# Block-diagonal attention operands filled by DMA copies, with the 32 tokens of a quadrant side by side

**Trace summary.** The page is one execution under the profiler, slowest core; times in us unless marked ns, Lnnn a source line. Parts: engine busy times, 40 slices in busy tenths (PEclk is TensorE's granted clock), DMA queues, the critical chain, the costliest instruction groups (busy, mean ns, idle before and its releaser), DMA issues.

```text
span 2823.4 us, 50067 instructions
## 1 busy us (share of the span) xinstructions
PE 2538.1 (90%) x21104; PEld 1333.3 (47%) x21104; DVE 2233.1 (79%) x2820; ACT 798.2 (28%) x903; POOL 612.6 (22%) x485
## 2 busy tenths in 40 slices
PE   1469999999999999999999999999999999999995
PEld 0135545445544545454454545554454554445553
DVE  6878888787878878787887778878777887878775
ACT  4632323222222222232323222222223232222321
POOL 3331312222122222212222131222213122221200
PEclk9789999999999999999999999999999999999997
DMA  4200000000000000000000000000000000000000
GB/s 200 99 4 19 19 19 11 19 19 9 19 19 19 11 9 26 12 19 19 19 11 9 26 11 19 11 19 19 9 27 11 19 11 19 19 9 19 16 9 16
DMA packets 20933, 63.42 MB, mean 22 GB/s; under 512 B 2817, under 2 KB 11137, under 8 KB 19585
## 3 DMA queue, kind: packets, MB, share of 16 engines
q1 hardware_dynamic: 18432, 51.89, 4.9%
q0 software_dynamic: 2304, 8.39, 0.9%
HBM read 32.75 MB, written 27.53 MB: 21 GB/s over the span
## 4 chain that ended last, share of the span: by engine, by line
DVE 42%; PE 36%; issue 14%; ACT 7%; POOL 1%; DVEq 0%; DMA 0%; POOLq 0%; ACTq 0%
PE pj L881 23%; DVE area L512 17%; DVE area L500 5%; PE ps_s L924 4%; PE ps_c L941 4%; DVE area L493 2%; DVE area L662 2%; DVE area L649 2%; DVE smax L647 2%; DVE ssum L651 2%; ACT area L824 2%; PE ps_t L875 2%; ACT area L784 2%; ACT area L831 2%; PE pj L980 1%
## 5 line engine op out<-in xcount | busy, mean ns | idle before, releaser
L881 PE MATMUL pj<-area 128*128 128x512 f16 x9216 | 2051.6, 381 | 122.7 <-DVE area L500 91.7
L881 PEld LDWEIGHTS pj<-area 128*128 128x128 f16 x9216 | 886.0, 98 | 1194.4 <-DVE area L500 110.1
L512 DVE TENSOR_TENSOR area<-area 32x1024 f16<-32x1024 f32 x384 | 592.9, 1544 | 4.7
L336 POOL TENSOR_TENSOR area<-area,srec 128x1024 f32<-128x1024 f32 x48 | 135.3, 2819 | 1324.5 <-DVE srec L655 1324.5
L789 ACT ACTIVATE area<-area 32x1024 f16<-32x1024 f32 x384 | 403.1, 1050 | 7.0
L500 DVE STREAM_TRANSPOSE area<-pj 128x512 f32<-128x512 f32 x288 | 307.0, 1067 | 86.0 <-PE pj L881 83.6
L293 POOL TENSOR_SCALAR rs<-mv 128x1 f32<-128x1 f32 x96 | 53.5, 557 | 742.1 <-DVE mv L484 742.0
L784 ACT ACTIVATE area<-ps_t 128x1024 f16<-128x1024 f32 x96 | 98.2, 1023 | 348.4 <-PE ps_t L875 347.3
L834 ACT ACTIVATE area<-area 128x1024 f16<-128x1024 f32 x47 | 49.7, 1057 | 499.3 <-DVE area L505 499.3
L505 DVE SCALAR_TENSOR_TENSOR area<-area,biasT 128x1024 f32<-128x1024 f32 x144 | 177.1, 1230 | 5.2
L924 PE MATMUL ps_s<-area 128*128 128x32 f16 x4608 | 124.0, 178 | 37.7 <-issue 37.7
(11 more groups left out here) (147 smaller groups left out, 1795.4 us busy)
## 6 DMA issues: line engine op xcount, KB each, us to landing
out_rows<-area SPq DMA_DIRECT2D x48, 512.0 KB, 2.7
area<-in_wq SPq DMA_DIRECT2D x2, 2048.0 KB, 12.6
area<-in_wk SPq DMA_DIRECT2D x2, 2048.0 KB, 21.9
area<-in_wv SPq DMA_DIRECT2D x2, 2048.0 KB, 30.9
area<-in_craw SPq DMA_DIRECT2D x32, 128.0 KB, 2.1
area<-in_wb SPq DMA_DIRECT2D x2, 2048.0 KB, 10.2
power_tables<-area SPq DMA_DIRECT2D x1, 2304.0 KB, 6.9
area<-power_tables SPq DMA_DIRECT2D x32, 72.0 KB, 2.0
```

The costliest lines, as they stand in the source:

```text
L336: g.tensor_tensor(out=p3, in0=p3, in1=srec[:, :, None].broadcast_to([P, 32, 32]), op=ALU.mult)\
L512: ins = v.tensor_tensor(diag[q, 1, :, q], src[q, :].rearrange("p (t b) -> p t b", b=32), diag[q, 0, :, q], ALU.subtract)
L881: ins = t.matmul(dst, xT[:, x, k, :], w[:, k, y, HALF * half:HALF * (half + 1)], start=(k == 0 and a == 0), stop=(stop and k == KC - 1 and ...
```

**Starting point.**

| what | value |
|---|---|
| time, median of 3 runs | 2818.72 us (2818.58 to 2823.94) |
| span of the profiled execution | 2823.4 us |
| TensorE matmul busy | 2538.1 us, 90% |
| TensorE weight load busy | 1333.3 us, 47% |
| VectorE busy | 2233.1 us, 79% |
| ScalarE busy | 798.2 us, 28% |
| GpSimd busy | 612.6 us, 22% |
| chain that ended last | VectorE 42%, TensorE 36%, issue 14%, ScalarE 7% |

**Reference program.**

```python
h = concatenate([tok(A_abslog, A_phase, x, 1024), embed(x_txt, tables)], axis=1)
n = layernorm(h)
q, k, v = ((n @ w.T + b).reshape(B, S, 32, 32) for w, b in ((wq, bq), (wk, bk), (wv, bv)))
scores  = einsum('bshd,bstd->bsht', q, k) / sqrt(32)      # 32 x 32 per token
context = einsum('bsht,bstd->bshd', softmax(scores), v)
h = h + context.reshape(B, S, E)
n = layernorm(h)
p = softmax(n @ gate_W.T);  w = top_2(p) / sum(top_2(p))
hid = einsum('td,erd->ter', n, A) * (w_dense[:, :, None] * 2.0)
h = h + n @ W_base.T + einsum('ter,eor->to', hid, B)
```

**Change tried.** The high and low parts of q and v are now made across all 128 partitions at once, in contiguous buffers (`d_hi`, `q_lo`, `v_lo`), and SyncE's DMA queue copies them into the blocks of `diag`: four copies for each part of q and of v, 16 a tile, each of 32 partitions with one run of 2 KB. For that, the transposes and bias additions of q and v keep the tokens innermost, and `diag` is laid out as (part, column, token), so the stationary operand of one token takes every 32nd element: columns are 64 bytes apart, where they were next to each other. The other edits in the diff make room for `d_hi` by sharing small buffers, or move waits and the row store.

```diff
...
 TW = 2 * NA + 2 * NB + 2 * NI
 NIT = 16
 SHIFT = 2
+TI = TQ
+TB = TQ // TI
 NTILE = 3 * NIT
 VOCAB_OLD, VOCAB = 8000, 8032
 EPS = 1e-5
...
         rs1 = sb("rs1", [P, 2], F32)
         rs2 = sb("rs2", [P, 2], F32)
         smax = sb("smax", [P, 32], F32)
-        ssum = sb("ssum", [P, 32], F32)
-        srec = sb("srec", [P, 32], F32)
-        moe = sb("moe", [P, 96], F32)
+        ssum = smax
+        srec = ssum
+        moe = sb("moe", [P, 58], F32)
         midx = sb("midx", [P, 8], U32)
         hsf = sb("hsf", [P, NL], F32)
+        ssq, root = (hsf[:, 32 * i:32 * i + 32].rearrange("p (n k) -> p n k", n=4) for i in range(2))
         hs2 = sb("hs2", [P, 2, NL], F16)
         hsT = sb("hsT", [P, P], F16)
 
...
         kT2_words = view(D)
         kT2 = kT2_words.bitcast(F16).rearrange("p (s e) -> p s e", s=2)
         diag_words = view(4 * D)
-        diag = diag_words.bitcast(F16).rearrange("p (s t m) -> p s t m", s=2, m=P)
+        diag = diag_words.bitcast(F16).rearrange("p (s b m i) -> p s b m i", s=2, m=P, i=TI)
         h1_at = at[0] + D
         h_buf = [view(D) for _ in range(3)]
         s_mat = view(2 * NI * NCH)
...
         x1T = view(D).bitcast(F16).rearrange("p (s k t) -> p s k t", s=2, k=KC)
         qT = view(D)
         kvT = view(D)
+        q_lo, v_lo = (x.bitcast(F16)[:, 0:D] for x in (qT, kvT))
 
         def stage(c, count=1):
 
...
                              tab_dram[:, bass.ds(2 * q, 2), :]).then_inc(S["tab_in"], 16)
                 sp.dma_start(c_in, craw[bass.ds(q, 1), :, :].rearrange("a p e -> p (a e)")).then_inc(S["c_in"], 16)
 
+            def place(part, src, done):
+
+                for r in range(G):
+                    q = slice(32 * r, 32 * r + 32)
+                    sp.dma_start(diag[q, part, :, q, :], src[q, :].rearrange("p (b e) -> p b e", b=TB))\
+                        .then_inc(S[done], 16)
+
+            def place_q(count, freed=None):
+                sp.wait_ge(S["q_hi"], count)
+                if freed is not None:
+                    sp.wait_ge(S["ctx_ps"], freed)
+                place(0, d_hi, "dqh_in")
+                sp.wait_ge(S["q_lo"], count)
+                place(1, q_lo, "dql_in")
+
+            def place_v(count):
+                sp.wait_ge(S["v_hi"], count)
+                place(0, d_hi, "dvh_in")
+                sp.wait_ge(S["v_lo"], count)
+                place(1, v_lo, "dvl_in")
+
+            def held(x):
+                return x if isinstance(x, int) else sp.snap(x)
+
             load_tok(0)
             load_weight(sp, "b", wb)
             sp.wait_ge(S["sv_done"], 1)
             load_tok(1)
+            sp.wait_ge(S["diag0"], 1)
+            place_q(1)
 
             def step(i, s, last):
                 j = 3 * i + s
+                now, then, rows = held(j + 1), held(j + 2), held(2 * j)
+                sp.wait_ge(S["scores"], now)
+                place_v(now)
+                if not (isinstance(j, int) and j == 0):
+                    sp.wait_ge(S["fev"], rows)
+                    sp.dma_start(out[bass.ds(P * (j - 1), P), :], h_buf[(s + 2) % 3]).then_inc(S["row_out"], 16)
+                if not (last and s == 2):
+                    place_q(then, now)
                 if s != 1 and not last:
                     q = 2 * i + (2 if s == 0 else 3)
                     sp.wait_ge(S["sv_done"], q)
                     load_tok(q)
-                if not (isinstance(j, int) and j == 0):
-                    sp.wait_ge(S["fev"], 2 * j)
-                    sp.dma_start(out[bass.ds(P * (j - 1), P), :], h_buf[(s + 2) % 3]).then_inc(S["row_out"], 16)
 
             for s in range(3):
                 step(0, s, False)
...
 
             def evac(n, u):
 
-                dst = (qT, kvT, kvT)[u // 2].rearrange("p (t b) -> p b t", b=32)[:, 16 * (u % 2):16 * (u % 2) + 16, :]
+                w, heads = u // 2, slice(16 * (u % 2), 16 * (u % 2) + 16)
                 dve.wait_ge(S["proj"], 6 * n + u + 1)
-                v.transpose(dst, pj[u % 2][:, :].rearrange("p (b t) -> p b t", t=32)).then_inc(S["evac"], 1)
+                if w == 1:
+                    dst = kvT.rearrange("p (t b) -> p b t", b=32)[:, heads, :]
+                    src = pj[u % 2][:, :].rearrange("p (b t) -> p b t", t=32)
+                else:
+                    dst = (qT, None, kvT)[w].rearrange("p (c b i) -> p b c i", b=32, i=TI)[:, heads, :, :]
+                    src = pj[u % 2][:, :].rearrange("p (b c i) -> p b c i", c=TB, i=TI)
+                v.transpose(dst, src).then_inc(S["evac"], 1)
 
             def add_bias(n, w):
-                t3 = (qT, kvT, kvT)[w].rearrange("p (t b) -> p t b", b=32)
                 dve.wait_ge(S["evac"], 6 * n + 2 * w + 2)
-                v.scalar_tensor_tensor(t3, t3, QKV_DOWN, biasT[:, w, :][:, None, :].broadcast_to([P, 32, 32]),
-                                       ALU.mult, ALU.add).then_inc(S["biased"], 1)
-
-            def diag_lo(src, hi_sem, lo_sem, n, quadrants=range(G)):
-                for r in quadrants:
-                    q = slice(32 * r, 32 * r + 32)
-                    dve.wait_ge(S[hi_sem], G * n + r + 1)
-                    ins = v.tensor_tensor(diag[q, 1, :, q], src[q, :].rearrange("p (t b) -> p t b", b=32),
-                                          diag[q, 0, :, q], ALU.subtract)
-                if r == G - 1:
-                    ins.then_inc(S[lo_sem], 1)
+                if w == 1:
+                    t3 = kvT.rearrange("p (t b) -> p t b", b=32)
+                    b3 = biasT[:, w, :][:, None, :].broadcast_to([P, 32, 32])
+                else:
+                    t3 = (qT, None, kvT)[w].rearrange("p (b t) -> p b t", b=32)
+                    b3 = biasT[:, w, :][:, :, None].broadcast_to([P, 32, TQ])
+                v.scalar_tensor_tensor(t3, t3, QKV_DOWN, b3, ALU.mult, ALU.add).then_inc(S["biased"], 1)
+
+            def low_q(n):
+                dve.wait_ge(S["q_hi"], n + 1)
+                v.tensor_tensor(q_lo, qT, d_hi[:, :], ALU.subtract).then_inc(S["q_lo"], 1)
+
+            def low_v(n):
+                dve.wait_ge(S["v_hi"], n + 1)
+                v.tensor_tensor(v_lo, kvT, d_hi[:, :], ALU.subtract).then_inc(S["v_lo"], 1)
 
             def first_norm(n, slot, kind, q):
                 if kind == "tok":
...
             evac(0, 3)
             dve.wait_ge(S["scale"], 2)
             add_bias(0, 1)
-            dve.wait_ge(S["diag0"], 1)
-            diag_lo(qT, "dq_hi", "dq_lo", 0)
+            low_q(0)
             dve.wait_ge(S["k_hi"], 1)
             v.tensor_tensor(kT2[:, 1, :], kvT, kT2[:, 0, :], ALU.subtract).then_inc(S["k_lo"], 1)
             first_norm(1, 1, "tok", 0)
...
             dve.wait_ge(S["scale"], 3)
             add_bias(0, 2)
             split_lo(1, x1T, "x1_hi", "x1_lo")
+            low_v(0)
             scale_weight("b")
 
             back = 1.0 / (X_SCALE * QKV_DOWN)
...
                 dve.wait_ge(S["ssum_d"], 2 * j + 2)
                 v.tensor_scalar(srec[:, :], ssum[:, :], P_SCALE, None, ALU.mult).then_inc(S["srec_d"], 1)
 
-                diag_lo(kvT, "dv_hi", "dv_lo", j, (0, 1))
-                if more:
+                if more:
+                    dve.wait_ge(S["dql_in"], 16 * G * (j + 1))
                     evac(j + 1, 0)
-                diag_lo(kvT, "dv_hi", "dv_lo", j, (2, 3))
                 dve.wait_ge(S["pnorm"], j + 1)
                 v.transpose(pT, prob).then_inc(S["pT_d"], 1)
                 dve.wait_ge(S["p_hi"], j + 1)
...
                 if make:
                     first_norm(j + 2, (s + 2) % 3, kind, q)
                 if more:
+                    dve.wait_ge(S["dvl_in"], 16 * G * (j + 1))
                     for u in (2, 3):
                         evac(j + 1, u)
                     add_bias(j + 1, 1)
+                    low_q(j + 1)
 
                 dve.wait_ge(S["ctx_ps"], j + 1)
                 v.transpose(pT.rearrange("p (h d) -> p h d", d=32),
...
                     norm_apply(j + 2, (s + 2) % 3, mv1, rs1, "rstd1", "xn1")
                 split_lo(j, x2T, "x2_hi", "x2_lo")
                 if more:
-                    diag_lo(qT, "dq_hi", "dq_lo", j + 1)
                     evac(j + 1, 5)
                     add_bias(j + 1, 2)
                 if make:
                     split_lo(j + 2, x1T, "x1_hi", "x1_lo")
+                if more:
+                    low_v(j + 1)
 
                 lg, e8, p8, t8 = (moe[:, 8 * k:8 * k + 8] for k in range(4))
                 w0, w1 = moe[:, 32:40], moe[:, 40:48]
...
                     act.wait_ge(S["proj"], before)
                 a.activation(xT[:, 0, :, :].rearrange("p k t -> p (k t)"), ps_t[:, :], ACT.Copy).then_inc(S[done], 1)
 
-            def diag_hi(src, done):
-                for r in range(G):
-                    q = slice(32 * r, 32 * r + 32)
-                    a.activation(diag[q, 0, :, q], src[q, :].rearrange("p (t b) -> p t b", b=32), ACT.Copy)\
-                        .then_inc(S[done], 1)
+            def high_q(n):
```

(39 more changed lines are left out.)

**Predicted.** TensorE was taken to bound the tile loop; 5.3 us a tile for strided loads against 2.5 us gained left 2.8 us, 132 us over 47 tiles, and a forecast of 2940 us, range 2715 to 3120.

**After the run.** The kernel now needs 23.9% more time.

The changed kernel took 3495.32 us (median; 3493.96 to 3497.56) against 2819.74 us: a ratio of 1.2389, interval 1.2371 to 1.2406, so some 676 us more. The prediction had the direction, but its range ended at 3120 us.

The account below looks back on a forecast made before the run.

Parts of the forecast that it names:

- its 3.2 us of idle time a tile: Tile loop: TensorE idles only 3.2 us in each tile of about 56, capping VectorE's savings at some 150 us in all.
- the forecast counted 2.5: Tile loop: 2.5 us a tile gained from VectorE's savings, before the cost of strided loads on TensorE.
- VectorE saves its fills, and the projections' waits nearly go: VectorE: two subtractions replace 592.9 us of fills; four transposes lose about half a microsecond each; projections' 122.7 us nearly go.
- A load with scattered columns runs at half rate: Both block-diagonal stages: loads with columns 64 bytes apart exceed 27.7 ns, so 192 loads cost 5.3 us more a tile.
- The net: Tile loop: strided loads' cost less VectorE's gain, 2.8 us a tile slower, 132 us over 47 tiles.
- The copies have most of a tile to land, outside the path: Tile loop: copies have most of a tile to land and lie outside the path.
- The 55.7 us that TensorE's transposes wait stay: Ahead of line 875: 55.7 us of waiting stay, as the low half of q stands in front of the context transpose.

**Why the prediction was wrong.**

The measured outcome, 3495.32 us against 2819.74, has two causes. The larger is the stride: with the stationary columns 64 bytes apart each of the 192 weight loads a tile took 63.4 ns, where columns side by side took 26.7. The smaller is an order on SyncE's queue: the tables and coefficients from which GpSimd generates token rows were loaded behind the copies of q. With these loads back in their old place, ahead of the copies, reading at the stride took 3155.89 us and reading the same buffer side by side 2732.19 us: 423.7 us. With columns side by side, moving the loads back took the time from 3092.93 to 2732.19 us: 360.7 us. With the stride kept, it took off 339.4 us, the largest part of the 555 us by which the forecast of 2940 us fell short. Kernels that read side by side multiply other blocks than those of the tokens; they show the time alone.

- *TensorE bounds the loop, and VectorE's savings can bring no more than its 3.2 us of idle time a tile.* This held. With both costs taken away the kernel was 86.8 us faster than before, 1.8 us a tile over 47 tiles, where the forecast counted 2.5. About 1 us a tile was lost again ahead of TensorE's transposes, as the last step below tells.
- *VectorE saves its fills, and the projections' waits nearly go.* This held: the fills went from 592.9 to 117.3 us of subtractions, the waits from 122.7 to 39.6 us. Only 91.7 us of the 122.7 were waits for VectorE's transposes, and these fell to 9.1 us; the rest, in the set-up, stayed. The transposes that became contiguous lost a third of a microsecond (1.07 to 0.72 us), not half of one.
- *A load with scattered columns runs at half rate, 5.3 us more a tile.* That the stride makes the loads slow was right; this term of the sum was too small. The stages took 337.1 us more over 48 tiles, 7.0 us each, as a load went to 2.4 times its time. The price was read from a pair of VectorE's transposes, with and without a stride, which gave a hint at the kind of cost but no price for TensorE. Scattering alone is not what costs: columns 4 bytes apart loaded in 26.7 ns, as side by side.
- *The net goes onto a clock that stays full.* This was never said, but the sum rests on it, and it failed. With the stride kept and the loads moved back, the granted clock was 1.00 ahead of a context stage, 0.92 in it and 0.78 in the projections after it, with TensorE busy throughout; with columns side by side it was 1.00 in all three. Against that kernel the projections were busy 101.3 us longer and the matmuls that generate token rows 41.7 us. So even with the loads moved back, the stride left the kernel at 3155.89 us, over the forecast's upper bound of 3120.
- *The copies have most of a tile to land, outside the path.* This step failed. They did land in time, but it looked only at the copies' landing and not at what waits behind them on the same queue. Eight issues of 0.59 us, held until the context stage ends, stood in front of the loads of tables and coefficients. Two tiles of three then had some 9 us in which TensorE waited for a norm's reciprocal square root, which stood behind GpSimd's six late products.
- *The 55.7 us that TensorE's transposes wait stay, since the low half of q now stands in front of the context transpose.* This failed: they became 325.6 us, through the late loads. The figure was also misread: 48.2 us of the 55.7 were a single wait in the set-up, as the line below shows, so it was no price of a tile. The reason given had no effect beside the slow stages: with the stride kept and the loads moved back, the wait was 52.8 us. With columns side by side it was 99.1 us, about 1 us a tile more than before, as VectorE was still forming the low half of q when the context stage ended.

TensorE's waits ahead of the transposes in the kernel before (us in total, times, longest):

```profile
PE ps_t L875 <- DVE area L488: 55.7, 3, 48.2
```

**What to carry to other kernels.**

Before a stationary operand is laid out so that a DMA run gets long, look at the distance between its columns: in a stage bound by loads of 16-bit elements 4 bytes cost nothing here, 8 bytes 30% a load, and 16 bytes or more over twice the time, with the clock's fall on top. No run shows a layout that has both long DMA runs and close columns, as the kernels with closer columns read blocks that do not belong to the tokens. When copies join a queue, follow every transfer that is issued behind them to the engine that waits for it, and from there to what stands behind it on that engine. A wait's sum is divided by the number of tiles only after its longest single wait is taken off.

**What the runs showed of the hardware that was not expected.**

The time of a strided load does not follow TensorE's clock: a stage of 96 took 6.15 us at a granted clock of 0.66 and 6.05 to 6.13 us at 0.90 to 0.92. Inside such stages, a stretch of 2.0 us held 34 loads at a granted clock of 0.51 in the changed kernel, and 34 at 1.00 in the one with the loads of the tables moved back. What sets it, then, is not TensorE's clock.

A stage of slow loads lowers the clock though TensorE's record shows no idle time in it: after a context stage of 96 loads in 6.1 us the projections ran, for some microseconds, with their loads 0.43 us apart, at the lower of the clock's two levels (1.2 GHz). After the same 96 loads in 2.5 us the clock stayed at 1.00, its higher level (2.4 GHz).
